# Four PSUM banks for the turned tokens of later batches, and two waits for the output weights moved to their first use

### What is the reference?

```python
def _L0_cond_ref(x, t_emb, w_q, b_q, ..., w_o, b_o, ..., w_ada, b_ada):
    ada = t_emb @ w_ada + b_ada
    sh_msa, sc_msa, g_msa, sh_mlp, sc_mlp, g_mlp = jnp.split(ada, 6, axis=-1)
    residual = x
    xn = layer_norm(logmap0(x))
    xm = expmap0(xn * (1 + sc_msa) + sh_msa)
    q = _to_heads(plin(xm, w_q, b_q))      # plin: expmap0(logmap0(x) @ w + b)
    k = _to_heads(plin(xm, w_k, b_k))
    v = _to_heads(plin(xm, w_v, b_v))
    qt, kt, vt = (logmap0(q), logmap0(k), logmap0(v))
    scores = jnp.einsum('bhqd,bhkd->bhqk', qt, kt) / math.sqrt(HD)
    attn = jax.nn.softmax(scores, axis=-1)
    out_h = expmap0(jnp.einsum('bhqk,bhkd->bhqd', attn, vt))
    attn_out = plin(_from_heads(out_h), w_o, b_o)
    ...

x = x + _L0_cond_ref(x, cond_1024[:, None, :], ...)
x = x + _L1_cond_ref(cond_1024, x, ...)    # gated recurrence over 512 steps
x = x + _L2_cond_ref(x, cond_1024, ...)    # shared and routed experts
x = x + _L3_cond_ref(x, cond_1024, ...)    # gated experts
return x
```

### What was edited?

The four turned tiles of batches 1 to 3 go to banks 4, 5, 2 and 3; batch 0 keeps 4, 5, 4, 5, since its turns come when banks 2 and 3 still hold modulation sums. The wait of tiles 2 and 3 for the copies of tiles 0 and 1 stays for batch 0; a later batch waits once, at its first tile, for all copies of the batch before. In `attend` the waits for the weights and the bias move from the start of TensorE's and VectorE's programs to the first `out_product` and the first `add_bias`.

```diff
@@ project_to_heads
+        def turn_bank(i, j):
+
+            return (4, 5, 4, 5)[j] if i == 0 else (4, 5, 2, 3)[j]
...
                     for j in range(NT):
                         pe.wait_ge(u_ready, i * NT + j + 1)
-                        if j >= 2:
-                            pe.wait_ge(u_copied, i * NT + j - 1)
+                        if i == 0 and j >= 2:
+                            pe.wait_ge(u_copied, j - 1)
+                        elif i and j == 0:
+                            pe.wait_ge(u_copied, i * NT)
                         for k in range(2):
-                            mm = pe.transpose(PS[:, 4 + j % 2, k * P:k * P + P], U[:, j, k * P:k * P + P], ident[:])
+                            mm = pe.transpose(PS[:, turn_bank(i, j), k * P:k * P + P], U[:, j, k * P:k * P + P], ident[:])
                         mm.then_inc(u_turned, 1)
...
                 def copy_u(i):
                     for j in range(NT):
                         act.wait_ge(u_turned, i * NT + j + 1)
-                        act.activation(UT[:, i % 2, j, :, :].rearrange("p k t -> p (k t)"), PS[:, 4 + j % 2, 0:D], ACT.Copy).then_inc(u_copied, 1)
+                        act.activation(UT[:, i % 2, j, :, :].rearrange("p k t -> p (k t)"), PS[:, turn_bank(i, j), 0:D], ACT.Copy).then_inc(u_copied, 1)
...
+                i = 0
                 for j in range(NT):
                     act.wait_ge(u_turned, j + 1)
-                    act.activation(UT[:, 0, j, :, :].rearrange("p k t -> p (k t)"), PS[:, 4 + j % 2, 0:D], ACT.Copy).then_inc(u_copied, 1)
+                    act.activation(UT[:, 0, j, :, :].rearrange("p k t -> p (k t)"), PS[:, turn_bank(i, j), 0:D], ACT.Copy).then_inc(u_copied, 1)
@@ attend
             def _(pe):
-                pe.wait_ge(loads, 144)
-
                 def turn_qk(i, j):
...
                 def out_product(i, j):
 
+                    if i + j == 0:
+                        pe.wait_ge(loads, 144)
                     pe.wait_ge(attn_copied, i * NT + (j + 1 if i == B - 1 else NT))
...
                 def add_bias(i, j):
+                    if i + j == 0:
+                        dve.wait_ge(loads, 144)
                     dve.wait_ge(attn_mm, pair(i, j))
...
                 dve.wait_ge(mask_ready, 2)
-                dve.wait_ge(loads, 144)
                 for j in range(NT):
                     scale_qk(0, j)
```

### Where does the old version spend its time?

One profiled execution on the slowest core, in us unless ns is written; L12 is line 12 of the kernel. 1 busy time (PEld: TensorE's weight loads), 2 busy tenths in 40 slices (PEclk: granted clock), 3 DMA queues, 4 the chain that ended last, 5 costly groups with the idle time before them and its releaser, 6 DMA issues. The chain is left out here.

```text
span 2266.9 us, 77538 instructions
## 1 busy us (share of the span) xinstructions
PE 2050.9 (90%) x31937; PEld 1653.3 (73%) x31937; DVE 1573.0 (69%) x8502; ACT 833.4 (37%) x2939; POOL 9.3 (0%) x6
## 2 busy tenths in 40 slices
PE   6789942972899999999999999999899999999998
PEld 2423322861799999999999999999777777668887
DVE  5646567456788888888888888887665555665665
ACT  2367743345222222222222222222221221265664
POOL 0000001000000000000000000000000000000000
PEclk9889975995555555555555555555599999999999
DMA  2000010001000000000000000000100000011320
GB/s 101 0 8 1 1 49 0 1 1 52 8 13 13 9 13 13 9 13 13 13 9 13 13 13 9 8 4 4 40 1 1 0 1 1 1 61 53 104 82 38
DMA packets 25594, 44.57 MB, mean 20 GB/s; under 512 B 4244, under 2 KB 17172, under 8 KB 24984
## 3 DMA queue, kind: packets, MB, share of 16 engines
q1 hardware_dynamic: 25240, 39.62, 5.3%
HBM read 37.52 MB, written 2.10 MB: 17 GB/s over the span
## 5 line engine op out<-in xcount | busy, mean ns | idle before, releaser
L1343 PE MATMUL gate_sums<-fresh_parts,u_parts 128*128 128x4 f16 x6144 | 281.0, 170 | 1.7 <-DVE fresh_parts L1539 0.4
L1343 PE MATMUL gate_sums<-reset_parts,u_parts 128*128 128x4 f16 x6144 | 278.5, 169 | 2.7 <-DVE reset_parts L1525 0.9
L1343 PEld LDWEIGHTS gate_sums<-fresh_parts,u_parts 128*128 128x128 f16 x6144 | 238.1, 107 | 52.2 <-DVE fresh_parts L1539 1.2
L1323 PE MATMUL gate_sums<-x_parts,w_x_parts 128*128 128x64 bf16 x2304 | 267.7, 230 | 0.0
L1343 PEld LDWEIGHTS gate_sums<-reset_parts,u_parts 128*128 128x128 f16 x6144 | 236.1, 106 | 28.9 <-DVE reset_parts L1525 4.5
L1400 ACT ACTIVATE r_gate<-gate_sums 128x8 f32<-128x8 f32 x512 | 91.0, 178 | 444.8 <-PE gate_sums L1343 444.8
L1343 PE MATMUL gate_sums<-state_parts,u_parts 128*128 128x4 f16 x6144 | 252.4, 168 | 0.0
L1343 PE MATMUL gate_sums<-kept_parts,u_parts 128*128 128x4 f16 x6144 | 245.2, 168 | 0.0
L1343 PEld LDWEIGHTS gate_sums<-state_parts,u_parts 128*128 128x128 f16 x6144 | 220.7, 105 | 0.0
L1343 PEld LDWEIGHTS gate_sums<-kept_parts,u_parts 128*128 128x128 f16 x6144 | 202.8, 105 | 17.2
L1405 ACT ACTIVATE candidate<-gate_sums 128x8 f32<-128x8 f32 x512 | 91.1, 178 | 215.7 <-PE gate_sums L1343 215.7
(11 more groups left out here) (444 smaller groups left out, 3990.3 us busy)
## 6 DMA issues: line engine op xcount, KB each, us to landing
e_weights_raw<-in_l SPq DMA_DIRECT2D x16, 1024.0 KB, 7.4
next_weights<-in_l SPq DMA_DIRECT2D x28, 256.0 KB, 2.8
x_tokens<-in_x SPq DMA_DIRECT2D x1, 2048.0 KB, 12.2
ff_out<-in_l SPq DMA_DIRECT2D x2, 1024.0 KB, 6.3
next_raw<-in_l SPq DMA_DIRECT2D x2, 1024.0 KB, 7.2
out_t<-xt SPq DMA_DIRECT2D x2, 1024.0 KB, 3.9
w_ada_sb<-in_l SPq DMA_DIRECT2D x1, 1536.0 KB, 6.7
w_qkv_sb<-in_l SPq DMA_DIRECT2D x1, 768.0 KB, 13.6
```

Source lines behind the costliest of these rows:

```text
L1323: pe.matmul(gate(half, g)[:, :, m, :], Wx[:, wp, k, w], XP[:, half, xp, k, :].rearrange("p (t b) -> p t b", b=B), start=False, stop=False, ...
L1343: mm = pe.matmul(out[:, m, :], U[:, u, k, w], parts[:, part, k, :], start=False, stop=last, skip_group_check=True)
```

### How fast was the old version?

| | before |
|---|---|
| median of three runs | 2272.6 us |
| the profiled execution | 2268.67 us |
| its span | 2266.9 us |
| TensorE matmul busy | 2050.9 us (90%) |
| VectorE busy | 1573.0 us (69%) |
| ScalarE busy | 833.4 us (37%) |
| mean granted TensorE clock | 0.72 of full speed |

### What was predicted before the run?

The prediction took TensorE to set the pace in the projections, with VectorE and ScalarE following. Savings of 7.7 + 1.4 + 6.1 = 15.2 us ahead of serial stages gave 2257 us, range 2250 to 2263.

### Did it help?

Change in run time: -0.71%.

| | before | after |
|---|---|---|
| median | 2272.64 us (4 runs, 2268.13 to 2275.12) | 2255.32 us (4 runs, 2253.10 to 2259.86) |
| ratio | | 0.9929, 95% interval 0.9906 to 0.9951 |
| the profiled execution | 2268.67 us, span 2266.9 us | 2259.86 us, span 2258.1 us |

The account below looks back on a forecast made before the run.

Parts of the forecast that it names:

- The pause in the turns: Projections, turns of three batches: 9.2 us of waits for ScalarE's copies go, less 0.5 us a batch; 7.7 us off.
- The clock: Projections, 48 product matmuls behind the last pause: 16.0 us at full rate, not 17.34; 1.4 us off.
- The moved waits: Start of attention: VectorE's 6.14 us wait for the output bias falls out whole; 6.1 us off.
- Serial stages that only move earlier: Stages behind the projections and attention's start: serial and only moved earlier, with all 15.2 us saved ahead of them.
- The way in which it could have been slower: Attention: TensorE's 165 us of matmuls at clock 0.85, not 0.95, cost some 19 us, giving 2276 us; chance slower 0.02.
- The sum: Whole kernel: 7.7 + 1.4 + 6.1 = 15.2 us off, giving 2257 us.

### Why was the prediction right?

**The main cause.** The kernel got 17.3 us faster by the medians (2272.64 to 2255.32 us) because TensorE no longer stops in the middle of a batch's turns for ScalarE, and because VectorE no longer waits at the start of attention for a bias that it needs a batch later. By the traces the projections end 9.9 us earlier (7.3 us of pauses, 2.5 us of products at a higher clock, and 0.2 us that was there before the first changed turn), and the moved waits give another 6.1 us: attention's first scaling moved from 119.89 to 103.89 us. With the banks alone this scaling came 10.3 us earlier and with the moved waits alone 5.9 us, 16.2 us together, where the whole change gave 16.0. The times add up less closely: the kernel took 2262.2 us with the banks alone and 2263.5 us with the moved waits alone beside 2273.2 us before, and the product of the two ratios, 0.9946 x 0.9960 = 0.991, lies just inside the interval of the whole change, 0.9906 to 0.9951.

**The pause in the turns: right.** The prediction took 7.7 us for three pauses of about 3 us, less 0.5 us each for the wait that stands behind, the bias of the tile whose bank the next product reuses. Measured from the start of a batch's turns to its next product, the three batches went from 4.48, 4.95 and 4.48 us to 2.21 us each, 7.3 us in all. The wait behind was the named one: the products now sit idle 0.58, 0.24 and 0.58 us for that bias, 1.4 us together. ScalarE's copies still start 3.4 to 3.6 us after a batch's first turn, as before, and nothing waits for them. The Trainium skill says the same of banks (Perfetto Trace Analysis, section "Matmuls"): independent groups should go round different PSUM banks, so that emptying one overlaps the next group's matmuls. The trace agrees, with 7.3 us.

**The clock: right in kind, the term too small.** The prediction counted back 1.4 us in the batch whose pause left the granted clock at 0.66, and nothing in the batch before it, where a longer idle time ahead of the turns stays. Measured, the last 48 product records went from 17.34 to 15.72 us, 1.6 us, and the 32 of the batch before from 13.00 to 12.10 us, 0.9 us: 2.5 us and not 1.4. The idle time of 4.3 us ahead of that batch's turns was still there and still left the clock at 0.50 in the turns, but without the second stop it rose sooner: it was 0.59 from 69 to 73 us and 1.00 from 73 us on, where before it was 0.50 from 74 to 79 us. The excess of 1.4 us that the prediction read in one batch is not fixed to it. In the kernel before, the first batch's 32 records took 10.49 us, the full rate, behind a pause of 3.12 us; with the moved waits alone, whose projections are the same code, they took 12.18 us behind a pause of 2.32 us. Over all three groups the two traces agree, 40.8 and 41.1 us, and the three traces with four banks take 37.7 to 38.4 us. That clock is not the whole gain was tested: with the pause kept and TensorE given products that nobody reads in it, the products behind ran at full rate (10.49 and 15.65 us), and the projections ended 4.8 us earlier, where removing the pause gave 9.9 us. The Trainium skill describes the pattern in TensorE: Matmul & The Clock Gate, section "A second HAM failure mode: psum-queue depth-cycling": in a bfloat16 kernel, frequent short stops between groups of matmuls made the clock swing between its two rates. The trace of before agrees in part: behind its third stop, of 3.12 us, the granted clock is 0.66 (92 to 97 us), but behind the first, just as long, it is 1.00 (54 to 66 us).

**The moved waits: right.** The prediction took off the 6.14 us whole, since nothing else at the start of attention was late. With the waits moved alone the first scaling came 5.9 us earlier; in the whole change 6.1 of its 16.0 us are left to them, once the 9.9 us of the projections are taken off. The weights and the bias landed long before their first use, at about 190 us.

**Serial stages that only move earlier: right for the median, as far as the runs can tell.** The two profiled executions are 16.0 us apart at attention's first scaling and 8.8 us apart at their end. In three stretches of unchanged code (attention up to its first copy of weighted values, from there to its last, and from the feed-forward's end to the recurrence) seven traces of this kernel and its variants take 218.0 to 222.8 us together, the profiled execution before taking the least and the one after the most, 4.8 us of the 7.2; and their times lie near the lowest of the kernel before (2268.67 us, median 2272.64) and at the highest of the kernel after (2259.86 us, median 2255.32). Two of these differences were followed, and both are clock. The first 16 score matmuls ran 4.48 us in the profiled execution before and 5.26 us with the banks alone, behind the same idle time of 11 us. And attention's middle stretch took 165.8 us after and 164.1 us before, since the granted clock fell once more there, to 0.51 from 178.0 to 181.5 us. That fall is in all three traces with four banks and in one of the four with two, so it doesn't hang on the banks alone; whether four banks make it more frequent, and why the clock rises earlier in some executions, was not settled. A steady cost behind the projections would have to be small: the banks alone put the first scaling 10.3 us ahead, and the kernel's time fell by 8.6 to 16.1 us (95% interval), which leaves room for some 2 us.

**The way in which it could have been slower** was a lower clock in attention, from 0.95 to 0.85. It didn't come: over the 190 us from about the first scaling on, the granted clock was 0.95 before and 0.94 after.

**The sum.** The prediction's 15.2 us stands beside 16.0 us by the traces at the first scaling and 17.3 us by the medians. The pauses came out 0.4 us smaller than predicted and the clock 1.1 us larger, so the two errors cancel in part, and that much of the closeness is luck.

### What carries over to other kernels?

When an engine stops in the middle of a stage for a buffer, look for the next wait behind it before pricing the removal: here 3 us of pause gave 2.3 to 2.7 us before any gain in clock, because a bias addition ended 0.2 to 0.6 us after the turns. Wait for a load where its data is first used; a wait at the head of a program holds up every engine that waits for that one (here 6 us). A gain of some microseconds is compared at a point just behind the changed code, since later stages of two profiled executions differ by several microseconds on their own.

### What did the runs show of the hardware?

- A product of 512 float32 columns took 0.88 us at the full clock and showed as two matmul records, so 7 of them took 6.17 us, twice the pause that they were to fill.
- TensorE's clock in the first scores of attention didn't follow the idle time right before them in these runs. With the gap ahead of attention filled with work that nobody reads, the granted clock was 0.94 from 100 to 110 us, with no stop over 1.1 us after 103.4 us, and it was 0.50 from 110 to 119 us while TensorE was busy throughout.
- Issuing the eight weight transfers at the start of attention took 3.59 us before and 4.69 us after; with the waits moved alone it was 5.25 us, and with the gap ahead of attention filled 3.60. What makes it longer is not shown. The weights landed some 80 us before their first use, so it cost nothing.
- A pause of TensorE did not always cost clock: behind one of 3.12 us the granted clock was 0.66, behind another, just as long and in the same execution, 1.00.
